# Node mask moved from the adjacency to the projected features in a two-layer graph network

## The diff under test

The mask no longer goes onto `adjT`. `save_h` moves from ScalarE to VectorE, where it multiplies the projection by `mask_ws` (the mask over WS) on its way from PSUM to `H`, and copies the mask into column D of `H` in place of the ones. The 1e-8 is added from a tile. The two semaphores `adj_masked` and `ones_made`, with GpSimd's fill of ones, go.

```diff
@@ gpsimd
+            own(g_.memset(att_eps[:, :], 1e-8))
...
-            g_.wait_ge(adj_masked, G)
-            g_.memset(H[:, :, :, D:D + 1], 1.0).then_inc(ones_made, 1)
             attend(0, 0)
@@ scalar
-            def save_h(g, p):
-                proj_made.wait(act, g + 1)
-                att_used.wait(act, g - 1)
-                act.activation(H[:, p, :, 0:D], bank(3 + p).rearrange("p (t d) -> p t d", t=T), ACT.Copy,
-                               scale=1.0 / WS).then_inc(h_saved.sem, 1)
...
                     n3_norm(g + 4, p)
-                    save_h(g + 1, 1 - p)
@@ vector
-            def mask_adj(g):
-                dve.tensor_tensor(tile(adjT, g, 1, GW).rearrange("p (t d) -> p t d", t=T),
-                                  tile(adjT, g, 1, GW).rearrange("p (t d) -> p t d", t=T),
-                                  cols[:, bass.ds(g * T, T)].unsqueeze(2).broadcast_to([128, T, D]),
-                                  ALU.mult).then_inc(adj_masked, 1)
...
             def extras(g, k, p):
-                if k == 1:
-                    mask_adj(g)
-                elif k == 4:
+                if k == 4:
                     ffn_add(g - 1, p)
...
+                    own(dve.tensor_scalar(mask_ws[:, :], cols[:, 0:B], 1.0 / WS, None, ALU.mult))
...
-            mask_adj(0)
             dve.sem_inc(prep_done, 1)
...
-                chain(dve.tensor_scalar(here[0], here[0], 1e-8, None, ALU.add))
+                chain(dve.tensor_tensor(here[0], here[0], att_eps[:, :], ALU.add))
...
+            def save_h(g, p):
+                proj_made.wait(dve, g + 1)
+                att_used.wait(dve, g - 1)
+                dve.tensor_copy(H[:, p, :, D:D + 1], cols[:, bass.ds(g * T, T)].unsqueeze(2))
+                dve.tensor_tensor(H[:, p, :, 0:D], bank(3 + p).rearrange("p (t d) -> p t d", t=T),
+                                  mask_ws[:, bass.ds(g * T, T)].unsqueeze(2).broadcast_to([128, T, D]),
+                                  ALU.mult).then_inc(h_saved.sem, 1)
...
                 if base + 2 < G:
                     n3_low(g + 2, q % 2)
+                if base + 1 < G:
+                    save_h(g + 1, (q + 1) % 2)
                 if base >= 2:
                     x3_stats(g - 2)
...
             begin_finish(LAST)
+            save_h(0, 0)
             n3_low(1, 1)
@@ tensor
             g1_project(0, 0)
-            pe.wait_ge(ones_made, 1)
             x2_saved.wait(pe, G)
```

More of the change, by code:

```diff
@@ L100, in graph_network @@
         epst = sb("epst", [128, 1])
+        att_eps = sb("att_eps", [128, T])
         router = sb("router", [128, 2 * E], fp16)
@@ L143, in graph_network @@
         mask2 = sb("mask2", [128, B])
+        mask_ws = sb("mask_ws", [128, B])
         frac = sb("frac", [128, 2, 2 * T])
@@ L215, in graph_network @@
         n2_added = count("n2_added", 2)
-        adj_masked = sem("adj_masked")
         logits_made = sem("logits_made")
@@ L238, in graph_network @@
         n3l_saved = count("n3l_saved")
-        ones_made = sem("ones_made")
         scores_made = count("scores_made")
@@ L647, in _ @@
             n3_high(1, 1)
-            save_h(0, 0)
             n3_norm(3, 1)
@@ L656, in _ @@
                     n3_norm(g + 4, p)
-                    save_h(g + 1, 1 - p)
             n3_high(G - 2, 0)
             sigmoid(G - 3, 1)
-            save_h(G - 3, 1)
             n3_high(G - 1, 1)
             sigmoid(G - 2, 0)
-            save_h(G - 2, 0)
             sigmoid(G - 1, 1)
-            save_h(G - 1, 1)
             sqrt(5)
```

## What the kernel has to compute

```python
h = jnp.einsum('bni,di->bnd', x, W) + b
logits = (h @ a1)[:, :, None] + (h @ a2)[:, None, :] + att_b
att = jax.nn.sigmoid(logits) * adj
att = att * mask[:, :, None] * mask[:, None, :]
att = att / (jnp.sum(att, axis=-1, keepdims=True) + 1e-08)
h_new = jnp.einsum('bij,bjd->bid', att, h)
return h_new * mask[:, :, None]
```

## Baseline

| what | value |
|---|---|
| time, median of 3 (all) | 619.26 us (618.31, 619.26, 622.47) |
| profiled execution: its time, its span | 621.52 us, 619.7 us |
| whole span, busy: PE, DVE, ACT, POOL | 78%, 68%, 67%, 48% |
| 230 to 255 us (experts), busy of 25.00: PE, DVE, ACT, POOL | 24.95, 18.15, 21.77, 21.28 us |
| 336 to 400 us (second graph layer), busy of 64.00: PE, DVE, ACT, POOL | 57.20, 53.70, 48.06, 38.01 us |
| L920 `mask_adj`, 16 times: shortest, median, longest | 691, 1598, 1689 ns |
| L636 `save_h` on ScalarE, 16 times | 572, 578, 599 ns |
| L1004 add of 1e-8, 128x4, 16 times | 170, 904, 1032 ns |
| L1006 `mask2` times reciprocal, 128x4, 16 times | 161, 164, 964 ns |

### Its profile

One profiled execution on the slowest core, in us unless ns is written; L12 is line 12 of the kernel. 1 busy time (PEld: TensorE's weight loads), 2 busy tenths in 40 slices (PEclk: granted clock), 3 DMA queues, 4 the chain that ended last, 5 costly groups with the idle time before them and its releaser, 6 DMA issues.

```text
span 619.7 us, 16699 instructions
## 1 busy us (share of the span) xinstructions
PE 484.6 (78%) x4565; PEld 391.1 (63%) x4566; DVE 420.2 (68%) x1055; ACT 416.6 (67%) x796; POOL 297.0 (48%) x269
## 2 busy tenths in 40 slices
PE   0199687036999999999967999635279999999990
PEld 0199666014666666666646877523169999899990
DVE  3658777927777777777774799978734446556465
ACT  4189677424888888888887888368424477675764
POOL 4545266505788888888862566546400111110100
PEclk9999855577999999999998999855569999999996
DMA  8524600055457476565500000000000001001013
GB/s 243 152 86 108 189 2 0 1 184 193 139 174 232 145 196 213 166 222 161 205 1 1 2 0 0 0 0 0 1 1 1 2 1 51 17 24 43 0 52 85
DMA packets 46464, 51.01 MB, mean 82 GB/s; under 512 B 5106, under 2 KB 28002, under 8 KB 46434
## 3 DMA queue, kind: packets, MB, share of 16 engines
q1 hardware_dynamic: 45504, 50.35, 26.4%
q10 hardware_dynamic: 932, 0.33, 0.3%
HBM read 45.96 MB, written 4.72 MB: 82 GB/s over the span
## 4 chain that ended last, share of the span: by engine, by line
PE 66%; DVE 14%; issue 7%; ACT 5%; DMA 4%; DVEq 1%; POOL 1%; SPq 1%; ACTq 0%; POOLq 0%
PE PS L1225 31%; PE PS L1340 14%; PE PS L1503 5%; PE PS L1252 3%; DMA X<-in_x 3%; DVE stats L783 3%; PE PS L1457 3%; PE PS L1292 2%; PE PS L1260 2%; ACT XN L491 2%; DVE frac L1004 2%; PE PS L1232 1%; DMA adj_in<-gate_rows 1%; DVE XN L799 1%; ACT adjT L712 1%
## 5 line engine op out<-in xcount | busy, mean ns | idle before, releaser
L593 ACT ACTIVATE PS<-PS,cols 128x512 f32<-128x512 f32 x128 | 84.7, 662 | 40.5 <-PE PS L1225 33.8
L1340 PE MATMUL PS<-w2h,hh 128*128 128x128 f16 x512 | 96.8, 225 | 15.1 <-POOL hl L422 14.8
L1340 PE MATMUL PS<-w2l,hh 128*128 128x128 f16 x512 | 96.2, 224 | 0.0
L1340 PE MATMUL PS<-w2h,hl 128*128 128x128 f16 x512 | 96.1, 224 | 0.0
L422 POOL TENSOR_TENSOR hl<-XN,hh 128x512 f16<-128x512 f32 x64 | 77.3, 1209 | 34.7 <-ACT hh L599 33.8
L422 POOL TENSOR_TENSOR hl<-ZT,hh 128x512 f16<-128x512 f32 x64 | 74.1, 1158 | 24.0 <-ACT hh L599 20.2
L1340 PEld LDWEIGHTS PS<-w2h,hh 128*128 128x128 f16 x512 | 51.4, 100 | 54.0 <-POOL hl L422 33.6
L491 ACT ACTIVATE XN<-X,nmr,rstd 128x128 f32 (+1 forms) x188 | 78.6, 484 | 7.0 <-DVE adjT L1057 3.7
L701 ACT ACTIVATE adj_in<-PS 128x512 f32<-128x512 f32 x64 | 38.2, 597 | 61.9 <-PE PS L1225 61.9
L457 POOL COPY hh<-XTh 128x512 f16 x16 | 9.9, 619 | 124.6 <-PE PS L1225 124.6
L1225 PE MATMUL PS<-raw,hT 128*128 x512 | 67.9, 276 | 1.1 <-issue 1.1
(11 more groups left out here) (253 smaller groups left out, 1330.8 us busy)
## 6 DMA issues: line engine op xcount, KB each, us to landing
adj_in<-gate_rows SPq DMA_DIRECT2D x8, 1024.0 KB, 8.3
hT<-gate_rows SPq DMA_DIRECT2D x8, 1024.0 KB, 7.0
raw<-gate_rows SPq DMA_DIRECT2D x8, 1024.0 KB, 9.0
spread<-gate_rows SPq DMA_DIRECT2D x8, 1024.0 KB, 6.7
adj_in<-in_adj SPq DMA_DIRECT2D x16, 256.0 KB, 2.6
out_dram<-X SPq DMA_DIRECT2D x16, 256.0 KB, 2.3
raw<-in_L_ffn_w SPq DMA_DIRECT2D x2, 512.0 KB, 5.0
raw<-in_L_ffn_W SPq DMA_DIRECT2D x1, 1024.0 KB, 8.7
```

Of the source, the lines that this page charges most:

```text
L593: act.activation(bank(gated_banks[k % 4]), bank(k % 2), ACT.Gelu, bias=cols[:, B + E + k % E:B + E + k % E + 1], scale=1.0 / WS).then_inc( ...
L1340: ins = pe.matmul(o, a[:, k % 4, s], c[:, w], start=(k == 0 and j == 0 and i == 0), stop=False, skip_group_check=True)
```

## Measured

The edit cost 0.94% of the run time.

The kernel after takes 625.19 us (median of four runs, 624.56 to 626.49), the kernel before beside it 618.78 us (four runs, 618.15 to 622.47): ratio 1.0094, 95% interval 1.0058 to 1.0131. It is slower by 0.9%; the interval leaves out 1, though the difference is small. The profiled execution took 624.56 us, its span is 622.7 us.

What follows compares the result with a forecast made beforehand. VectorE was taken to pace the second graph stage at 4.06 us a step; copy 0.95 plus eviction 0.60 less 0.76 given back, net 0.8 us over about 13 steps, adds 10 us: 629.5 us, range 619.0 to 638.0.

Steps and rivals of the forecast that it cites:

- this wait: Second graph stage: VectorE's new 128x4 mask copy waits until GpSimd's L432 ends, costing about 0.95 us a step.
- The give-back: Second graph stage: shifted some 1.55 us past GpSimd's multiply, the 1e-8 add drops to about 0.17 us, returning 0.76.
- The tile form of the add: Second graph stage: adding 1e-8 from two SBUF tiles should not free the 0.93 us add from GpSimd's multiply.
- The stage's sum: Second graph stage: net 0.8 us a step over about 13 steps, 10 us in all.
- the sixteen 1.6 us masking multiplies that go away there stood beside the path; I count nothing for them: Expert stage, TensorE busy 24.95 of 25 us, VectorE 18.15: removing VectorE's masking multiplies was counted as no gain.

## Looking back

### Why the forecast of slower held, and which of its steps failed

The kernel went from 618.78 to 625.19 us, ratio 1.0094 (interval 1.0058 to 1.0131). The forecast was 629.5 us (range 619.0 to 638.0), with a chance of 0.70 on slower by over 1% and 0.26 on within 1%. The direction and the range held; the measured 0.94% lies just inside 1%, in the less likely of these two classes, though its interval reaches over the line.

**Main cause, shown.** In the second graph layer VectorE sets the pace, and the change gave it two operations more per step: a copy of the mask column (128x4, SBUF to SBUF) and the eviction of the projection (128x512 from PSUM). Together they lengthened the step by 0.70 us and the stage by 8.2 us (59.1 to 67.3 us from its first to its last row-sum scale). The copy comes while GpSimd adds the residual, and in twelve steps it takes 0.95 us, until GpSimd is done, where it takes 0.16 us when GpSimd is idle. With the copy replaced by an operation of the same size at the same place that reads one input from PSUM, it took 0.15 us under the same GpSimd add, the step fell from 4.76 to 4.04 us, and the stage to 59.2 us. That kernel took 617.6 us, faster than before (ratio 0.9957, interval 0.9934 to 0.9979), because the gain of the expert stage, told below, was then no longer outweighed. The forecast had this wait right, and its cost nearly so. That the copy waits (0.95 us) and the operation with one SBUF input does not (0.15 us) agrees with what the Trainium skill states in "SBUF — State Buffer", section "Who interferes with whom": copies of VectorE can enter two-port modes, and in such a mode, or with two SBUF inputs against a GpSimd operation that reads SBUF, an operation of VectorE contends for a pair of ports that it shares with GpSimd; one with at most one SBUF input outside those modes does not. Whether the copy ran in such a mode, no trace here shows. A reciprocal from SBUF to SBUF, also 128x4, did not wait under GpSimd's multiply (0.18 us, as elsewhere).

**The give-back, right.** The forecast said that the add of 1e-8, which had waited for GpSimd's multiply in each step, would come late enough to wait no more, and give back 0.76 us. Counted to the start of the next operation it went from 0.97 us to 0.20. With the eviction back on ScalarE (without the mask) and the copy left where it was, the copy still took 0.96 us, but the step was only 4.16 us, the stage 59.7 us, and the kernel took 617.25 us. So the growth is not the cost of either operation by itself: the step had about 0.8 us of waiting to fill, each addition alone fits nearly into it, and both together exceed it by 0.70 us.

**The tile form of the add, right.** The forecast said that two SBUF inputs would not free the add. With that part alone in the kernel before, the add took 0.90 us and the kernel 620.53 us, against 620.57 us (ratio 1.000, interval 0.9981 to 1.0018).

**The stage's sum, a little high.** The forecast took 0.8 us over 13 steps, 10 us. The step grew by 0.70 us, because the eviction starts 0.87 us behind the copy's start and not 0.95 us. Only twelve copies waited in full, and the stage grew by 8.2 us.

**The step that failed: "the sixteen 1.6 us masking multiplies that go away there stood beside the path; I count nothing for them".** They were worth about 4 us. From the first expert activation to the end of the drain (the work of the last group, when no next group fills the engines) the kernel took 203.9 us before and 199.6 us after; with the multiplies put back alone it took 203.5 us again, and the whole kernel 628.16 us, 3.0 us more than without. TensorE was busy 24.95 of 25 us, and that was read as a proof that no other engine could matter. But fifteen of the sixteen multiplies waited 0.9 us for GpSimd and then overlapped GpSimd's next subtraction, which took 1.33 us instead of 1.16. Its result is the operand of TensorE's first block of a group, which started that much later: 0.14 us a group, 2 us over the stage. In the busy share this hardly shows, for the matmul before it counts as busy for 0.38 us although the next can follow it after 0.21: of a delay of 0.17 us, 0.03 us appear as idle time. Most of the rest came in the drain, where ScalarE waited 1.67 us for VectorE with the multiply and 0.32 us without. In the traces they are the larger part of the forecast's error. Both misses, the 4 us at nothing and the 10 us for 8.2, made the forecast too high; the stages that the change touches grew by 3.9 us in sum, not by 10, and it is the width of the range that still held the result.

What is left open: the profiled executions differ by 3.0 us and the medians by 6.4. The profiled execution of the kernel before (621.52 us) was itself 2.7 us above its median. Of the 3.0 us, the two stages explain +3.9; -1.4 lies ahead of the expert stage and +0.7 behind the second graph layer. Over all six profiled kernels these two ends scatter by 1.4 and 1.0 us in no clear order by the change, so they may be noise; that is not shown.

### What to carry to other kernels

Before adding a tiny copy, add or product from SBUF to SBUF to VectorE, look at what GpSimd runs at that moment: four elements in a partition cost as much as GpSimd has left, here 0.95 us, while an operation that takes one of two inputs from PSUM went through in 0.15 us. Waits inside a step are room: price what is added to a step together, against the waits it fills, and not operation by operation. And a busy share of 99% does not put other engines' work beside the path: compare the period of a group, and look at the drain at the end of the stage by itself.

### What the runs showed of the hardware that was not expected

A wait between VectorE and GpSimd goes both ways. The masking multiply takes 0.69 us when GpSimd is idle and 1.60 us under GpSimd's 1.16 us subtraction; GpSimd's next subtraction, which starts before the multiply ends, then takes 1.33 us. In that way work that VectorE had time for reached TensorE, the engine with the least idle time, within the same group, while ScalarE's copies kept their places.
